# Query projection with Wq in two scaled f16 halves and the positional table's parts stacked in one operand

### Which function is being tuned?

```python
q = x @ Wq.T + _pe(S, D)[:, None, None, :]
q5 = jnp.swapaxes(q.reshape(H, Wd, S, NH, depth), 2, 3)
k_t = jnp.swapaxes(q5, 3, 4)
bmm_qk = jnp.einsum('hwink,hwijm->hwinm', q5 * scale, k_t)
qk = jax.nn.softmax(bmm_qk, axis=-1)
qk = jnp.einsum('hwink,hwijm->hwinm', qk, k_t)
attn_weights = jax.nn.softmax(qk, axis=-1)
out = jnp.einsum('hwijk,hwikn->hwijn', attn_weights, q5)
attn_out = out.reshape(S, H, Wd, NH * depth) @ Wfc.T
o1 = _ln(x + attn_out, g1, be1)
ffn = jax.nn.relu(o1 @ W1.T + b1) @ W2.T + b2
return _ln(o1 + ffn, g2, be2)
```

### What was edited?

Wq is kept as two f16 parts (high and remainder). Each partition (a row of the transposed Wq, for each of 4 chunks) is multiplied by a power of two that is taken from the sum of the squares of its 2048 values; the weighted sums, which lie in the same partitions, are multiplied by the inverse before they are split into three bf16 parts. `project_q` then has 4 x (2 x 4) matmuls with Wq in place of 4 x (3 x 4). The three bf16 parts of the positional table lie in partitions 0 to 31, 32 to 63 and 64 to 95 of one operand, where before they stood behind each other in 32 partitions and three operands; the mask that sums e per position writes its sums into all three groups of partitions. So the table takes one matmul for each 128 rows, with all 24 columns, in place of three with 24, 16 and 8. The table is loaded by three transfers per block with a semaphore of their own.

```diff
-        wqp = sb("wqp", [P, NP, NC, D], bf16)
+        wqp = sb("wqp", [P, 2, NC, D], f16)
-        peb = sb("peb", [P, 2, NP, D], bf16)
+        peb = sb("peb", [P, 2, D], bf16)
...
             def load_x(b, slot):
                 sp.dma_start(xb[:, slot].rearrange("p t f -> p (t f)"), x_v[b]).then_inc(dma_x[slot], 16)
-                sp.dma_start(peb[0:SPB, slot], pe_v[b]).then_inc(dma_x[slot], 16)
+
+            def load_pe(b, slot):
+                for g in range(NP):
+                    sp.dma_start(peb[g * SPB:(g + 1) * SPB, slot], pe_v[b][:, g]).then_inc(dma_pe[slot], 16)
...
# ScalarE, start
             act.wait_ge(dma_wqT, 16)
-            act.activation(wqp[:, 0], wqT_st, ACT.Copy).then_inc(wq_split, 1)
+            act.activation(squares, wqT_st, ACT.Square, accum_out=bnd[:, 4:5]).then_inc(wq_squares, 1)
...
-            act.wait_ge(wq_split, 2)
-            act.activation(wqp[:, 1], wqT_st, ACT.Copy).then_inc(wq_split, 1)
+            act.wait_ge(wq_scale, 1)
+            act.activation(wqp[:, 0], wqT_st, ACT.Copy, scale=sc[:, 4:5]).then_inc(wqhi_ready, 1)
...
# VectorE, xbar_out, every block
                 dve.wait_ge(xs_ready, n + 1)
+                dve.tensor_scalar(xs[:, 0:NC], xs[:, 0:NC], isc[:, 4:5], None, ALU.mult).then_inc(xs_scaled, 1)
+                dve.wait_ge(xs_scaled, n + 1)
                 dve.tensor_copy(xsp[:, :, 0], xs[:, :, :]).then_inc(xs_split, 1)
...
# VectorE, start
-            for rows in (slice(SPB, 2 * SPB), slice(2 * SPB, 4 * SPB)):
-                dve.memset(peb[rows].rearrange("p s g f -> p (s g f)").bitcast(f32), 0.0).then_inc(pe_rows_zeroed, 1)
+            dve.memset(peb[NP * SPB:P].rearrange("p s f -> p (s f)").bitcast(f32), 0.0).then_inc(pe_rows_zeroed, 1)
             x_rest(0, 0)
             dve.wait_ge(dma_masks, 16)
-            dve.tensor_copy(masks_b[:, :, :], masks_sb[:, P:3 * P].rearrange("p (a n) -> p a n", a=2)).then_inc(masks_ready, 1)
+            dve.tensor_copy(masks_b[:, 0], masks_sb[:, P:2 * P]).then_inc(masks_ready, 1)
+            dve.tensor_copy(masks_b[:, 1, 0:NP * SPB].rearrange("p (g s) -> p g s", g=NP),
+                            masks_sb[:, 2 * P:2 * P + SPB].unsqueeze(1).broadcast_to([P, NP, SPB])).then_inc(masks_ready, 1)
+            dve.tensor_copy(masks_b[:, 1, NP * SPB:P], masks_sb[:, 2 * P + NP * SPB:3 * P]).then_inc(masks_ready, 1)
...
             x_part3(0)
-            dve.wait_ge(wrc_ready, 1)
-            dve.wait_ge(wq_split, 1)
-            dve.tensor_tensor(wqT_st, wqT_st, wqp[:, 0], ALU.subtract).then_inc(wq_split, 1)
-
+            dve.wait_ge(wq_squares, 1)
+            power_of_two(slice(4, 5), 0, wq_scale)
...
-            dve.wait_ge(wq_split, 3)
-            dve.tensor_tensor(wqp[:, 2], wqT_st, wqp[:, 1], ALU.subtract).then_inc(wq_split, 1)
+            dve.wait_ge(wqhi_ready, 1)
+            dve.scalar_tensor_tensor(wqp[:, 1], wqT_st, sc[:, 4:5], wqp[:, 0],
+                                     ALU.mult, ALU.subtract).then_inc(wqlo_ready, 1)
             xbar_out(0)
...
# TensorE, project_q, every block
+                te.wait_ge(dma_pe[slot], pe_loaded(n, slot))
                 for m in range(NC):
                     rows = slice(m * P, (m + 1) * P)
-                    for g in range(NP):
-                        w = (NP - g) * NH
+                    for a in range(2):
+                        w = (NP - a) * NH
                         for c in range(NC):
-                            te.matmul(aux[1][:, m * W:m * W + w], wqp[:, g, c, rows],
-                                      xsp[:, c, 0:NP - g].rearrange("p g h -> p (g h)"),
-                                      start=(c == 0 and g == 0), stop=False)
-                        mm = te.matmul(aux[1][:, m * W:m * W + w], peb[:, slot, g, rows],
-                                       xsp[:, NC + 1, 0:NP - g].rearrange("p g h -> p (g h)"),
-                                       start=False, stop=(g == NP - 1))
+                            te.matmul(aux[1][:, m * W:m * W + w], wqp[:, a, c, rows],
+                                      xsp[:, c, 0:NP - a].rearrange("p g h -> p (g h)"),
+                                      start=(c == 0 and a == 0), stop=False)
+                    mm = te.matmul(aux[1][:, m * W:(m + 1) * W], peb[:, slot, rows],
+                                   xsp[:, NC + 1].rearrange("p g h -> p (g h)"), start=False, stop=True)
                 mm.then_inc(o_done, 1)
```

More of the change, by code:

```diff
@@ L102, in conv_seq_kernel @@
         gmax = sb("gmax", [P, 1])
[L103 to L106, removed]
+        bnd = sb("bnd", [P, 5])
+        pw = sb("pw", [P, 5])
+        sc = sb("sc", [P, 5])
+        isc = sb("isc", [P, 5])
         cc = sb("cc", [P, 4])
@@ L139, in conv_seq_kernel @@
         dma_x = [sem("dma_x0"), sem("dma_x1")]
+        dma_pe = [sem("dma_pe0"), sem("dma_pe1")]
         dma_masks, dma_peR, dma_small, dma_rows = sem("dma_masks"), sem("dma_peR"), sem("dma_small"), sem("dma_rows")
@@ L149, in conv_seq_kernel @@
         xT_done, xT_ready, wrc_ready, r0_done = sem("xT_done"), sem("xT_ready"), sem("wrc_ready"), sem("r0_done")
-        wq_split = sem("wq_split")
+        wq_squares, wq_scale, wqhi_ready, wqlo_ready = sem("wq_squares"), sem("wq_scale"), sem("wqhi_ready"), sem("wqlo_ready")
+        xs_scaled = sem("xs_scaled")
         w1_squares, w2_squares = sem("w1_squares"), sem("w2_squares")
@@ L182, in x_loaded, with pe_loaded @@
         def x_loaded(n, slot):
-            return 16 * (n - slot) + 32
+            return 8 * (n - slot) + 16
+        def pe_loaded(n, slot):
+            return 8 * NP * (n - slot) + 16 * NP
         @block.sync
@@ L197, in _ @@
                 sp.dma_start(dst[:, :], src.unsqueeze(0).broadcast_to([P, D])).then_inc(dma_rows1, 16)
+            load_pe(0, 0)
             for q in range(4):
@@ L200, in _ @@
             load_x(1, 1)
+            load_pe(1, 1)
             for q in range(4):
@@ L219, in next_x @@
                 load_x(n, slot)
+                load_pe(n, slot)
             def store(b):
@@ L226, in _ @@
             load_x(2, 0)
+            load_pe(2, 0)
             sp.wait_ge(w2hi_ready, 1)
@@ L340, in squares_w1 @@
                 act.wait_ge(dma_w1[q], 16)
+                act.wait_ge(wq_squares, 1)
                 act.wait_ge(w1_squares, q)
@@ L677, in _ @@
             dve.wait_ge(bound_ready, 3)
-            power_of_two(slice(0, 3), 0, scales_ready)
+            power_of_two(slice(0, 3), 4, scales_ready)
             dve.scalar_tensor_tensor(c1, isc[:, 0:1], isc[:, 1:2], sc[:, 2:3], ALU.mult, ALU.mult).then_inc(hidden_scale, 1)
@@ L698, in _ @@
             dve.wait_ge(bound_ready, 4)
-            power_of_two(slice(3, 4), 4, w2_scale)
+            power_of_two(slice(3, 4), 8, w2_scale)
             dve.tensor_tensor(c2, isc[:, 2:3], isc[:, 3:4], ALU.mult).then_inc(hidden_scale, 1)
@@ L921, in _ @@
             te.wait_ge(dma_masks, 16)
-            te.wait_ge(dma_x[0], 32)
+            te.wait_ge(dma_x[0], 16)
             for c in range(NC):
@@ L955, in _ @@
             sum_wfc(range(0, 3))
-            te.wait_ge(masks_ready, 1)
+            te.wait_ge(masks_ready, 3)
             weighted_x(0, 0)
             sum_wfc(range(3, NH)).then_inc(wfcF_done, 1)
-            te.wait_ge(wq_split, 4)
-            te.wait_ge(pe_rows_zeroed, 2)
+            te.wait_ge(wqlo_ready, 1)
+            te.wait_ge(wqhi_ready, 1)
+            te.wait_ge(pe_rows_zeroed, 1)
             project_q(0, 0)
@@ L976, in _ @@
             te.wait_ge(wrB_ready, 4)
-            te.wait_ge(dma_x[1], 32)
+            te.wait_ge(dma_x[1], 16)
             for c in range(NC):
```

### Where does the old version spend its time?

How to read it: one execution, slowest core, us unless ns; L and a number is a source line. 1 busy time by engine, 2 the same in 40 slices (tenths; PEclk the granted TensorE clock), 3 DMA queues, 4 the chain that set the end, 5 groups by cost and what they waited for, 6 DMA issues and landing times.

```text
span 1452.3 us, 21802 instructions
## 1 busy us (share of the span) xinstructions
PE 1425.1 (98%) x8263; PEld 686.6 (47%) x8263; DVE 1009.2 (69%) x2157; ACT 477.8 (33%) x621; POOL 67.3 (5%) x92
## 2 busy tenths in 40 slices
PE   7999999999999999999999999999999999999996
PEld 6644444444444444444444444444444444444442
DVE  6788676777867777776777767776776777754424
ACT  5652323233332323333232332323233233232321
POOL 0000000000000000000000000000000000000001
PEclk8899999999999999999999999999999999999998
DMA  9202011110201102011110201102010110100100
GB/s 352 106 1 61 2 60 30 49 43 30 61 1 62 30 30 61 30 34 29 61 30 30 61 2 62 29 30 61 31 48 14 61 30 30 29 1 29 30 29 30
DMA packets 75276, 65.40 MB, mean 45 GB/s; under 512 B 63648, under 2 KB 63904, under 8 KB 71200
## 3 DMA queue, kind: packets, MB, share of 16 engines
q1 hardware_dynamic: 74736, 63.71, 14.5%
q10 hardware_dynamic: 432, 0.27, 0.1%
HBM read 31.47 MB, written 16.78 MB: 33 GB/s over the span
## 4 chain that ended last, share of the span: by engine, by line
PE 96%; DVE 2%; issue 1%; ACT 0%; DMA 0%; POOL 0%; SPq 0%; DVEq 0%; POOLq 0%; ACTq 0%
PE hps L875 45%; PE acc L904 15%; PE acc L899 15%; PE acc L900 15%; PE aux L817 1%; PE aux L837 1%; PE aux L848 1%; PE hps L938 1%; DMA peb<-in_pe_parts 0%; PE aux L840 0%; PE aux L932 0%; PE aux L999 0%; DVE scr L447 0%; PE acc L925 0%; PE hps L946 0%
## 5 line engine op out<-in xcount | busy, mean ns | idle before, releaser
L875 PE MATMUL hps<-oT,w1hi 128*128 128x512 f16 x2040 | 606.7, 379 | 0.0
L325 ACT ACTIVATE hhi<-hps,b1S,cc 128x512 f16<-128x512 f32 x256 | 199.8, 780 | 888.2 <-PE hps L875 888.2
L574 DVE TENSOR_TENSOR hlo<-hf,hhi 128x512 f16<-128x512 f32 x256 | 177.0, 692 | 349.1 <-ACT hf L329 349.0
L875 PE MATMUL hps<-oT,w1lo 128*128 128x512 f16 x1020 | 386.6, 379 | 0.0
L900 PE MATMUL acc<-w,hhi 128*128 128x512 f16 x1016 | 385.0, 379 | 0.0
L899 PE MATMUL acc<-w,hhi 128*128 128x512 f16 x1016 | 384.9, 379 | 0.0
L875 PEld LDWEIGHTS hps<-oT,w1hi 128*128 128x128 f16 x2040 | 199.7, 98 | 241.0 <-issue 0.5
L447 DVE SCALAR_TENSOR_TENSOR scr<-xb,wrB 128x512 f32<-128x512 f32 x448 | 286.6, 686 | 0.0
L904 PE MATMUL acc<-w,hlo 128*128 128x512 f16 x1016 | 260.7, 379 | 1.9 <-DVE hlo L574 1.9
L329 ACT ACTIVATE hf<-hps,b1S,cc 128x512 f32<-128x512 f32 x256 | 197.6, 772 | 0.0
L904 PEld LDWEIGHTS acc<-w,hlo 128*128 128x128 f16 x1016 | 99.2, 98 | 122.3 <-DVE hlo L574 2.9
(11 more groups left out here) (158 smaller groups left out, 801.3 us busy)
## 6 DMA issues: line engine op xcount, KB each, us to landing
xb<-in_x SPq DMA_DIRECT2D x16, 1024.0 KB, 5.0
out_y<-y SPq DMA_DIRECT2D x15, 1024.0 KB, 4.2
w<-in_w1T SPq DMA_DIRECT2D x4, 1024.0 KB, 14.8
y<-in_w2T SPq DMA_DIRECT2D x2, 1024.0 KB, 9.8
o1b<-in_w2T SPq DMA_DIRECT2D x2, 1024.0 KB, 15.7
peb<-in_pe_parts SPq DMA_DIRECT2D x16, 96.0 KB, 5.1
w1lo<-in_wqT SPq DMA_DIRECT2D x1, 1024.0 KB, 8.3
w1lo<-in_wfc SPq DMA_DIRECT2D x1, 1024.0 KB, 10.5
```

The source lines that it names most:

```text
L325: act.activation(hhi[:, s], hps[s][:, :], ACT.Relu, bias=b1S[:, j:j + 1], scale=c1).then_inc(hhi_ready, 1)
L574: dve.tensor_tensor(hlo[:, s], hf[:, s], hhi[:, s], ALU.subtract).then_inc(hlo_ready, 1)
L875: mm = te.matmul(hps[s][:, :].rearrange("p (t k) -> p t k", t=NT), w[:, c, cols_], oT[:, slot, o, :, c], start=(k == 0), stop=(k == 3 * NC ...
```

### What were the times without the change?

| | |
|---|---|
| time, median of 3 (lowest to highest) | 1451.81 us (1448.22 to 1452.65) |
| the profiled execution, its own time | 1454.1 us |
| span of its profile | 1452.3 us |
| TensorE matmul (PE) busy | 1425.1 us, 98%, 8263 instructions |
| weight loads (PEld) busy | 686.6 us, 47%, 8263 instructions |
| VectorE (DVE) busy | 1009.2 us, 69% |
| ScalarE (ACT) busy | 477.8 us, 33% |
| GpSimd (POOL) busy | 67.3 us, 5% |
| chain of work that ended last | PE 96%, DVE 2%, issue 1% |
| mean granted TensorE clock | 0.988 of full |

### What did the forecast say?

The prediction took TensorE to bound the kernel, so 24 fewer matmuls at 25 ns save 0.60 us in each of 16 blocks: 9.6 us off 1451.8, giving 1442.2 us, 8 times in 10 between 1438.0 and 1446.5.

### Did it help?

Run time went down by 0.65%.

| | before | after |
|---|---|---|
| median of 9 executions each (lowest to highest) | 1451.0 us (1447.24 to 1454.59) | 1440.14 us (1438.05 to 1446.88) |
| the profiled execution, its own time | 1454.1 us | 1439.87 us |
| span of its profile | 1452.3 us | 1438.1 us |
| mean granted TensorE clock in it | 0.988 | 0.992 |

The ratio is 0.9935, with a 95% interval of 0.9919 to 0.9951: faster by 0.65%, or about 9.4 us of 1451.0 (7.1 to 11.8). The two medians lie 10.9 us apart; both numbers come from nine executions that spread over 7 to 9 us.

The account below looks back on a forecast made before the run.

Parts of the forecast that it names:

- The price of one matmul: In each block's query projection on TensorE: 25 ns each, 60 matmuls in 1.50 us; 24 fewer give 0.60 us a block.
- the price goes by the count and not by the columns: In the projection: 25 ns each though columns are 24, 16 or 8; the table's wider matmul costs nothing over the three replaced.
- Nothing given back in the blocks: VectorE's added scaling op, some 0.3 us with its wait, lies beside TensorE's path, with over 3 us free before the projection.
- The start: Before block 0's projection at 28.42 us: scaled copy ends near 18.90, remainder near 23.4; keeps its 0.6 us, give or take tenths.
- The sum: Whole kernel: 16 blocks x 0.60 = 9.6 us off 1451.8, so 1442.2 us.
- The way to the other side: In the projection: f16 operand against bf16 columns at 50 ns, 1.8 us a projection, 1457 us; chance of slower 0.03.

### Why was the prediction right, and what the profiles alone would have made of it?

**The main cause.** The kernel is faster because TensorE, which waited only about 2 us in all between the start and the last block, has 24 fewer short matmuls to issue in each of 16 blocks, and each of them cost 25 ns, whether it had 8, 16 or 24 columns. With 24 spare matmuls of 8 columns put back into each block and everything else as changed, the kernel took 1450.74 us against 1450.62 us of the kernel before, a ratio of 1.0003 (0.9992 to 1.0014), and the step from block to block was 86.65 us, as before, against 86.05 for the change. Each short matmul went together with its own 128x128 weight load, so no run says which of the two sets the 25 ns.

**The price of one matmul, predicted at 25 ns from 60 in 1.50 us: held.** After the change 36 take 0.91 us. The claim that the price goes by the count and not by the columns held too: one of 24 columns in place of three with 24, 16 and 8 saved two, and with only the table stacked, and Wq still in three parts, each block step was 0.20 us shorter for 8 matmuls.

**Nothing given back in the blocks, predicted from over 3 us of room: held.** The added op of VectorE is 0.24 us, the sums' last part starts at 601.72 and is read at 605.15, and TensorE has no wait at the projection. The step from block to block went from 86.65 to 86.05 us, the whole 0.60.

**The start, predicted to keep its times (scaled copy done near 18.9 us, remainder near 23.4, block 0's projection at 28.42) but for its own 0.6 us: it held in that the new work delays nothing, and was too simple for the rest.** Squares, scale and scaled copy were through at 16.6 us, the remainder at 22.3 us, ahead of the projection, which started at 25.04 us in the profile, 3.4 us earlier than before. The prediction left out that the first matmuls no longer wait for the table behind x, 0.8 to 0.9 us; with nothing but the table's transfer moved the ratio was 0.9992 (0.9979 to 1.0005), so this term is small and not resolved. It also left out the start's clock, which reached its higher level at times from 22 to 29 us in six profiled executions.

**The sum, 9.6 us, for 1442.2 us.** The ratio says 9.4 us (7.1 to 11.8), so the size of the sum was right. The median after, 1440.14 us, lies 2.1 us under the forecast; the kernel before had a median of 1451.0 instead of 1451.8 in the same comparison, and either kernel's executions lie within a stretch of 7 to 9 us.

**The way to the other side, a dearer f16 operand at 50 ns, for 1457 us: it did not happen.** 32 of the 36 matmuls keep an f16 operand in the array against bf16 columns, at the same 25 ns. (The price of 1457 us took all 36 at 50 ns; with 50 for the 32 and 25 for the other 4 the projection would take 1.7 us and the kernel about 1455.)

**What the two profiles alone would have said.** They lie 14.2 us apart, half as much again as the change is worth. What is left over 9.6 us, 4.6 us, lies ahead of the regular block steps: 6.4 us gained up to block 1's output projection, 1.8 us lost at a pause near 125 us. A part of the gain is the clock, which reached its higher level at 22 us in one profiled execution and after 28 us in the other: ten f32 matmuls that the change does not touch took 2.26 us there against 4.46. Over many executions little of it is left: the changed kernel with 24 spare matmuls back in each block had this early rise too (22.5 us) and took as long as the kernel before, at most 1.2 us less by its interval. The profiled execution of the kernel before, 1454.1 us, also took longer than any of the 28 others (1447.75 to 1452.86). The median granted clock was 0.992 for the kernel before (28 executions, those of the experiments) and for the kernel after (9), and among the executions at exactly 0.992 the kernel before took 1450.2 to 1451.0 us (three of them) and the kernel after 1439.9 to 1440.5 us (four). If each of these executions is brought to 0.992 at 1.1 us for each 0.001 of the clock (a line through the 28), the means are 1450.3 and 1440.5 us, 9.8 apart, where the count gives 9.6.

### What carries over to other kernels?

Where TensorE is the limit and a matmul has few columns (8 to 24 here), count matmuls, not columns: stack small contractions in the partitions of one operand, and prefer a format that needs fewer parts. Check by the distance of starts, not by the durations shown, whose medians were 169 to 173 ns here for something that costs 25. When a start runs at a changing clock, measure the change by the step from block to block, which was 86.64 or 86.65 us in every regular block of three kernels with 60 matmuls in the projection, and not by the difference of two spans.

### What did the runs show of the hardware that had not been expected?

- Short matmuls hardly felt the lower clock level. The 48 matmuls of the weighted sum took 1.26 us at a granted clock of 0.50 (26 ns each) and 1.19 us at 1.00 (25 ns), both in the kernel before, while ten f32 matmuls of 256 columns took 4.46 us at 0.50 and 2.26 us at 1.00. The 25 ns are therefore not work of the array that scales with its clock. The second row of 48, of the chain that ended last:

```profile
607.58 1.19 PE aux L817 x48
```

- The executions' times follow the mean granted clock: over the 28 executions of the kernel before it was 0.990 to 0.994, and a straight line gives 1.1 us for each 0.001 of it. The Trainium skill, "TensorE: Matmul & The Clock Gate", section "What's actually happening", says that the point where the clock rises depends on where the kernel's first matmul falls in the chip's own free-running measuring, and that it varies from run to run; the spread of the same program's mean clock fits that, but no run here shows the rise itself in two executions of one kernel.
- Whether the start's clock is also a matter of the kernel stays open. In six profiled executions, one of each kernel, it reached 1.00 at 21.8, 22.5 and 23.2 us in the three with Wq in f16 halves (the change, the change with 24 spare matmuls, the change with the table as before) and at 26.6, 28.3 and 29.0 us in the three with Wq in bf16 parts (only the table stacked, only the table's transfer moved, the kernel before), read in windows of 0.5 us. Six executions can fall so by chance. If it is the kernel, it is worth little: the changed kernel with the spare matmuls belongs to the early ones, and its ratio to the kernel before was 1.0003 (0.9992 to 1.0014).
- The one pause of TensorE in the first blocks, where the low part of the hidden values comes late, fell differently. In the kernel after it was a single one of 2.2 us near 125 us, and the clock was at its lower level after it; windows of that kernel, columns as above:

```profile
122.00:124.00 2.00, 2.00 (x11) 1.00 0.00 0
124.00:126.00 2.00, 0.77 (x4) 1.00 0.00 0
126.00:128.00 2.00, 1.07 (x5) 0.90 0.00 0
128.00:130.00 2.00, 2.00 (x6) 0.50 0.15 30
130.00:132.00 2.00, 2.00 (x8) 0.75 1.11 203
132.00:134.00 2.00, 2.00 (x11) 1.00 1.16 220
```

  Six matmuls started in 2 us where eleven do at the higher level. In the kernel before the pause was split in two, 1.4 us and 0.5 us, and the granted clock stayed at 1.00. So it was in the profiles of all four kernels of the experiments, with a first pause of 1.1 to 1.9 us, a second of 0.5 us and the clock at 1.00 throughout. Two of these have the new splitting of Wq, and one of them the whole change beside the count, so what set the single pause off stays open.
